# Where fourteen projection jobs stand among the eighteen lead units of a two-pass attention

**Trace summary.** One profiled execution on the slowest core, in us unless ns is written; L12 is line 12 of the kernel. 1 busy time (PEld: TensorE's weight loads), 2 busy tenths in 40 slices (PEclk: granted clock), 3 DMA queues, 4 the chain that ended last, 5 costly groups with the idle time before them and its releaser, 6 DMA issues.

```text
span 346.6 us, 7495 instructions
## 1 busy us (share of the span) xinstructions
PE 314.3 (91%) x2884; PEld 192.0 (55%) x2885; DVE 228.0 (66%) x548; ACT 194.0 (56%) x415; POOL 111.7 (32%) x203
## 2 busy tenths in 40 slices
PE   4698969999999999999967899999996899999996
PEld 1454624444444444344556667777795357766665
DVE  4979899988988898767434034322331866779665
ACT  3266549988889988867355653233345265512221
POOL 5517413244632343223556203333443211110000
PEclk9999989999999999999999999999999999999999
DMA  7859955940409005060161372000000400000101
GB/s 171 175 124 209 172 149 125 215 83 2 157 19 291 5 2 170 19 184 3 44 193 41 89 201 72 18 12 19 21 19 18 121 0 3 0 2 0 30 3 30
DMA packets 35827, 27.83 MB, mean 80 GB/s; under 512 B 5627, under 2 KB 33070, under 8 KB 35792
## 3 DMA queue, kind: packets, MB, share of 16 engines
q1 hardware_dynamic: 33622, 25.27, 29.3%
q0 software_dynamic: 1280, 1.88, 1.7%
q10 hardware_dynamic: 890, 0.20, 0.3%
HBM read 11.89 MB, written 5.26 MB: 49 GB/s over the span
## 4 chain that ended last, share of the span: by engine, by line
PE 75%; DVE 7%; ACT 7%; issue 4%; DMA 2%; POOL 1%; ACTq 1%; another core or an unknown queue 1%; SPq 0%; DVEq 0%; POOLq 0%
PE psum L1603 13%; PE psum L1797 11%; PE psum L1878 7%; PE psum L1545 4%; PE psum L1866 4%; PE psum L1569 4%; PE psum L1785 4%; DVE nmax L1144 3%; PE psum L1621 3%; PE psum L1735 2%; ACT parts L882 2%; PE psum L1981 2%; PE psum L1572 2%; PE psum L1472 1%; PE psum L1973 1%
## 5 line engine op out<-in xcount | busy, mean ns | idle before, releaser
L1144 DVE TENSOR_REDUCE nmax<-psum 128x2 f32<-128x1024 f32 (+2 forms) x88 | 102.7, 1212 | 10.5 <-PE psum L1545 6.5
L882 ACT ACTIVATE parts<-psum 128x512 f32<-128x512 f32 (+1 forms) x88 | 45.2, 568 | 8.4 <-PE psum L1569 8.0
L1797 PE MATMUL psum<-p_more,kcat 128*128 128x320 f32 (+2 forms) x160 | 40.2, 396 | 0.9 <-DVE p_more L1279 0.7
L770 POOL DMA_INDIRECT rows_back<-qcat,back_at x24 | 22.9, 952 | 50.7 <-ACT qcat L915 43.3
L1283 DVE TENSOR_TENSOR qcat<-psum,qk_r 128x320 f32<-128x320 f32 (+2 forms) x40 | 16.7, 422 | 22.0 <-ACT qk_r L923 16.6
L1797 PEld LDWEIGHTS psum<-p_more,kcat 128*128 128x128 f32 x160 | 26.1, 190 | 9.1 <-issue 0.9
L923 ACT ACTIVATE qk_r<-psum 128x320 f32<-128x320 f32 (+2 forms) x40 | 15.4, 384 | 25.7 <-PE psum L1797 21.6
L1603 PE MATMUL psum<-parts,v_aug 128*9 128x256 f32 (+1 forms) x352 | 28.2, 366 | 0.0
L1878 PE MATMUL psum<-h_t,kcat 128*128 128x512 f32 x60 | 28.1, 594 | 0.0
L1545 PE MATMUL psum<-kcat,qcat 64*128 64x512 bf16 x128 | 25.3, 394 | 2.5 <-DVE nmax L1144 2.5
L1569 PE MATMUL psum<-qcat,kcat 64*128 64x256 bf16 x256 | 24.9, 273 | 1.2 <-ACT qk L882 0.5
(11 more groups left out here) (244 smaller groups left out, 621.9 us busy)
## 6 DMA issues: line engine op xcount, KB each, us to landing
kcat<-parts SPq DMA_DIRECT2D x18, 192.0 KB, 3.9
qcat<-parts SPq DMA_DIRECT2D x24, 128.0 KB, 3.7
kcat<-ones_b SPq DMA_DIRECT2D x8, 192.0 KB, 4.9
kcat<-in_L_ffn_wi_gate_dram SPq DMA_DIRECT2D x6, 256.0 KB, 4.4
kcat<-in_L_ffn_wi_up_dram SPq DMA_DIRECT2D x6, 256.0 KB, 4.7
kcat<-in_L_ffn_wo_dram SPq DMA_DIRECT2D x6, 256.0 KB, 5.4
parts<-in_L_ffn_w_dram SPq DMA_DIRECT2D x3, 512.0 KB, 5.3
rows_in<-zeros SPq DMA_DIRECT2D x1, 1290.0 KB, 5.7
```

The lines of the kernel that those rows point to most:

```text
L770: pool.indirect_dma_start(out=rows_back[:, :], out_offset=bass.IndirectOffsetOnAxis(ap=back_at[0:m, e, t:t + 1], axis=0), in_=eo[0:m, e % ...
L882: act.activation(p_slots[u % NPT][:, 0:w], s2_bank(s2_place[u])[:, 0:w], ACT.Exp, scale=SCALE).then_inc(p_in, 1)
L1144: dve.tensor_reduce(dst[:, :, n * g:n * (g + 1)], src.rearrange("p (r q k) -> p r q k", r=PAR, q=n), AX.X, ALU.max, negate=True).then_inc( ...
L1797: ins = pe.matmul(gate_up_bank(i, m)[:, 0:end - first], w_t[e][:, m, f * P:(f + 1) * P], xs_t[:, e % 2, first:end], start=True, stop=True)
```

**Starting point.**

| what | us |
|---|---|
| median of 3 runs | 349.39 |
| lowest and highest run | 348.33, 361.37 |
| the profiled execution | 348.33 |
| its span in the trace | 346.6 |
| TensorE busy | 314.3 (91%) |
| VectorE busy | 228.0 (66%) |
| ScalarE busy | 194.0 (56%) |
| GpSimd busy | 111.7 (32%) |

**Task.**

```python
q, k, v = _heads(x @ Wq + bq), _heads(x @ Wk + bk), _heads(x @ Wv + bv)     # x is layer-normed; 16 heads of 8
att = jnp.einsum('bhqd,bhkd->bhqk', q, k) * scale                           # causal
y = jnp.einsum('bhqk,bhkd->bhqd', jax.nn.softmax(att, axis=-1), v)
qc = _heads(x @ Wcq + bcq)
kc, vc = _heads(cross_input @ Wck + bck), _heads(cross_input @ Wcv + bcv)
attc = jnp.einsum('bhqd,bhkd->bhqk', qc, kc) * scale                        # no mask
y = y + jnp.einsum('bhqk,bhkd->bhqd', jax.nn.softmax(attc, axis=-1), vc)
y = y @ Wp + bp
```

**Modification.** In the kernel before, one job stands behind each of the units 0 to 13, and none behind units 14 to 17. Now the number of jobs done before unit `u` is `min(14, u * 14 // 17)`: none stands behind units 0, 5, 11 and 17, and one behind each of the others. The order of the jobs, their banks and all that the other engines do stay. The loop that ran left-over jobs is dropped; it was empty.

```diff
             done = 0
+            def mixed_before(unit):
+
+                return min(N_TO_MIX, unit * N_TO_MIX // (LEAD - 1))
+
             while done < pass1_before(0):
                 if done == 2:
                     pe.wait_ge(consts, N_CONSTS)
                 pass1_unit(done)
-                if done < N_TO_MIX:
-                    project(N_FIRST + done)
+                for j in range(mixed_before(done), mixed_before(done + 1)):
+                    project(N_FIRST + j)
                 done += 1
-            for j in range(N_FIRST + done, len(jobs)):
-                project(j)
             wait_taken(pe, len(jobs) - 1)
```

**After the run.** Change in run time: +0.9%.

The change made the kernel slower by 0.9%: 353.17 us median over 12 executions (351.55 to 367.28), ratio to the kernel before 1.009, 95% interval 1.005 to 1.013. The forecast was 349.1 us, at most 350.5. The ratio compares the shorter executions of both kernels alone, since each also has longer ones (six of twelve of the kernel before, 355.36 to 361.37 us, and two of twelve of the change), which put the plain median of the kernel before at 354.26 us.

A forecast was written before the change was run, and what follows sets the result against it. VectorE was taken to set the lead's pace, with TensorE at most two units ahead. Smaller gaps at units 9, 10 and 17, against a new 0.2 us gap at unit 16, summed to minus 0.2 us: 349.1 us, range 347.6 to 350.5.

The forecast's parts named there:

- VectorE's gaps: Ahead of units 9 and 10 in the lead: less pressure takes 0.2 us off VectorE's idle gaps of 0.60 us.
- only a shift: From unit 17: eight reductions follow without a gap; later stages get only unit 17's shift, none or up to 0.3 us sooner.
- TensorE stays busier, the clock should hold: Behind the turn: late jobs keep TensorE at work, against a granted clock of 0.73 of full in the kernel before.
- The forecast's sum: Whole change: gains and losses in the lead sum to minus 0.2 us, under the spread of the runs.
- The unit with sixteen masks: Unit 17, behind the turn: built in 0.9 us and not 1.47, taking some 0.2 us off its gap.
- The strongest way to a slower time: Clock falls all the same; late context jobs cost about 2 us each ahead of units 14 and 16; 350.9 us.
- The mis-sized term: Start of the second pass, if the clock falls all the same: 1.5 us later.

The follow-up runs named there:

- before, meeting forced: Kernel before, jobs unmoved, GpSimd's last subtraction of batch 3 made to wait until unit 10 is taken; 361.01 to 362.46 us, ratio 1.0386.

**Why the prediction was wrong.**

**What was forecast right.** Ahead of units 9 and 10 I expected VectorE's gaps to shrink by about 0.2 us; they went from 0.41 and 0.19 to 0.17 and 0.19 us. I said that from unit 17 on only a shift would be passed down the program. That nearly holds: unit 17 came 5.7 us later, the first values product of the second pass 6.2 us, since the clock was still low in parts of 52 to 60 us, and the first weight transpose behind the attention 6.2 us.

**The step that failed: "TensorE stays busier, the clock should hold".** The granted clock of TensorE fell to half and TensorE stood idle for longer than before. The forecast said that jobs moved behind the turn of the maxima (unit 13) would keep TensorE at work there. It looked only at where the jobs arrive and not at the place that they leave. After unit 10 VectorE takes no maxima while it splits those of the first part, and in the kernel before three jobs filled that time, so that TensorE waited only 0.31 us ahead of the turn. Now two filled it and it idled 3.24 us: 1.2 us more for the context values job that had left, and 1.7 us for a hold-up of VectorE that the next paragraph tells. Then the granted clock went to 0.79, 0.50, 0.85 and 0.57 of full in the four windows from 44 to 60 us, where the kernel before had 0.73, 0.84, 1.00 and 1.00, and the second late context values job took 2.08 us in place of 1.16. The forecast's sum, 0.2 us sooner at unit 17, has 4.2 us later in its place (5.7 less 1.5 us that were there before any changed instruction). Units 14 to 17, which had followed each other in 3.9 us (43.37 to 47.25), took 6.4 (46.54 to 52.90). The unit with sixteen masks, which I had at 0.9 us, took 1.51 (51.39 to 52.90), as slow as before.

**The part that was missing: GpSimd's work moves with the jobs.** The keys of batch 3 were projected later, so ScalarE's and GpSimd's splitting of them came later too. GpSimd's last subtraction, 2.61 us long, had run beside VectorE's first small cast and ended with it (0.84 us where the same cast took 0.18 elsewhere). Now it began at 40.49 us, and VectorE's subtraction on a 128x32 tile, 0.19 us before, began at 40.56 and lasted 2.58 us. The Trainium skill, "SBUF — State Buffer", section "Who interferes with whom", says that a VectorE instruction with two inputs in SBUF and a GpSimd instruction that reads SBUF block each other, the later one for as long as the other runs; the traces agree, with 2.56 to 2.60 us in all four kernels in which the two met this way. A forecast of work that is only reordered has to follow each moved job to its last consumer.

**The main cause of the slowdown, as far as it is shown, is the fallen clock.** The time from the reduction of unit 0 to the first values product of the second pass ("the lead" in what follows) went from 28.7 to 33.4 us, and 3.5 of these 4.7 us are the clock. With twelve unread products put into TensorE's idle time ahead of the turn, and the change otherwise as it was, VectorE was still held up for 2.58 us, but both late context jobs took 1.16 us and the lead was 29.9 us, against 33.4 with the change. The hold-up lengthened TensorE's idle time, and it has a price of its own at full clock. With GpSimd's subtraction put behind VectorE's split and every job as late as in the change, TensorE idled 0.85 us, the clock held, and the time from the start of the split to unit 14 fell from 6.2 to 3.8 us: 2.4 us for the hold-up. That kernel took 29.0 us in all, of which 1.5 were lost at half clock ahead of the split. With batch 3's jobs back in their old place as well nothing was lost there and the stretch took 27.4 us. So the 4.7 us are 3.5 for the clock and 2.4 for the hold-up, less about 1.2 us that late jobs gain when neither happens.

**A rival that the runs set aside, and what the hold-up does not explain.** Late jobs ahead of units 14 to 17 are not dear in themselves: the kernel with 27.4 us has them all. And with the last five jobs caught up behind units 11 to 13, so that none stood there, the stretch still took 32.8 us. But the meeting of GpSimd and VectorE in full is not needed either: with only the values jobs late VectorE was held for 1.25 us, TensorE idled 1.92 us, the clock fell, and the stretch took 33.3 us in the profiled execution. In each of the kernels in which TensorE stood still for 1.6 us or more ahead of the turn the clock then fell, and in each with 0.85 us or less and late jobs it held. The table has the stretch in three parts, whose borders are the reduction of unit 0, the start of the split, the reduction of unit 14, and the first values product:

| kernel | idle ahead of the turn, us | context jobs behind the turn, us | to the split | to unit 14 | to the first values product | in all, us |
|---|---|---|---|---|---|---|
| before | 0.31 | none left | 13.9 | 4.3 | 10.5 | 28.7 |
| change, unread products | 0.65 | 1.16 and 1.16 | 13.6 | 6.2 | 10.1 | 29.9 |
| change, GpSimd behind the split | 0.85 | 1.16 and 1.16 | 15.2 | 3.8 | 10.1 | 29.0 |
| the same, batch 3's jobs back | 0.85 | 1.16 and 1.16 | 13.6 | 3.8 | 10.1 | 27.4 |
| jobs caught up | 1.61 | 2.08 | 14.2 | 7.9 | 10.8 | 32.8 |
| only the values jobs late | 1.92 | 2.08 and 2.08 | 13.6 | 6.1 | 13.6 | 33.3 |
| before, meeting forced | 2.02 | none left | 13.9 | 6.1 | 10.6 | 30.7 |
| the change | 3.24 | 1.16, then 2.08 | 13.6 | 6.2 | 13.6 | 33.4 |

The length of that one wait is not all that decides. After the longest, 3.24 us, the next context job still ran at full clock, and in the kernel before the clock was at 0.73 from 44 to 48 us with 0.31 us ahead of the turn, behind waits of 0.42, 1.11 and 0.74 us between its last units.

**A second place that the change empties.** The change also takes the job from behind unit 0. In the four kernels with batch 3's jobs in their old place TensorE idled 0.65 or 0.66 us ahead of the third unit and the clock was at 1.00 from 24 to 32 us. In those with the order of the change it idled 1.43 us (the clock held), 1.74 us (0.81 and 0.77, 0.5 us lost) and 1.99 us (0.76 and 0.50, 1.5 us lost); in the trace of the change itself TensorE was late already and idled 0.83 us. That this order loses the clock there more often was not tested apart.

**The slower side was named, its size was not.** The strongest way to a slower time was given as the clock falling with context jobs of about 2 us ahead of units 14 and 16 and a second pass 1.5 us later, 350.9 us. The fallen clock is the largest part of the measured outcome, but only one of the two jobs, that ahead of unit 16, took 2.08 us; the one ahead of unit 14 took 1.16. The mis-sized term is the delay, 1.5 us, which measured 4.7 us: it left out the hold-up, and it let a fallen clock act on two jobs where it acted on most products from unit 15 to beyond unit 17.

**From the lead to the end.** The lead's 4.7 us and 1.5 us of a low clock ahead of the changed part (16 to 24 us, equal code) make the 6.2 us; the stage with the weights and the routing gave back 1.3 us, for a reason that was not followed. 4.7 - 1.3 = 3.4 us is 1.0% of 349 us, and the ratio measured was 1.009; with one trace of each kernel the match may be luck.

**What stays open.** Each kernel has one trace, and the clock falls in some executions and not in others: the kernel with only the values jobs late ran in 345.91 us at a mean clock of 0.995 once and above 361 us three times. How often each idle time costs the clock was not measured. The causes are shown for the lead, and not for the whole time. With GpSimd's subtraction behind the split 4.4 of the lead's 4.7 us were won back, but the whole time stayed at a ratio of 1.0055 (0.9988 to 1.0121). With batch 3's jobs back as well the lead was 1.3 us shorter than in the kernel before, and yet the four shortest of its five executions took 349.55 to 351.02 us where the two shortest of the kernel before beside it took 347.73 and 348.35. If these few times are typical, something behind the lead takes that back. In seven of the eight traces the clock was low in parts of 180 to 212 us (0.50 from 196 to 212 us in four of them), and only in that of the kernel before it stayed at 1.00; whether this is the cause was not tried.

**What to carry to other kernels.**

Moving work on the engine that has room empties the place it leaves; before jobs are spread evenly, look for the stretches in which the pacing engine does something else (here the split of the maxima) and leave enough jobs there to keep TensorE at work. Follow each moved job to what other engines do with its result, and see what their long instructions now run beside: a 128x32 subtraction on VectorE waited 2.4 us for a 128x1280 one on GpSimd. Where the end of a program depends on whether the clock holds in a later wait, judge a change by marks in the stage that it touches, beside the whole time, and by the parts of that stage: the 4.7 us here were two losses and a gain.

**What the runs showed of the hardware that was not expected.**

- A two-input VectorE instruction from SBUF, 0.19 us alone, took 2.56 to 2.60 us whenever GpSimd's two-input instruction had begun 0.07 to 0.10 us before it, and ended with it. A small cast was held too when GpSimd's instruction had begun before it (0.84 and 1.25 us against 0.18), but one that had begun before GpSimd's instruction ran at 0.18 us. VectorE's reductions from PSUM ran beside the same GpSimd instruction at 1.22 us as ever.
- Short waits were enough to lose the clock: with TensorE idle for 0.85 us ahead of the turn the granted clock stayed at 1.00 (2.4 GHz), and behind waits of 1.61 and 1.92 us the next job ran at 1.2 GHz, 2.08 us in place of 1.16. The wait alone does not tell: behind 3.24 us the next job still took 1.16 us, and the clock fell about 1.4 us after its start. The Trainium skill, "TensorE: Matmul & The Clock Gate", section "HAM oscillation — how this bites in real kernels", describes a kernel that loses its clock in the waits for transfers between its bursts of products; the traces agree in kind, with waits for VectorE of 1.61 to 3.24 us.
- Twelve products that nobody reads, 2.75 us of work in a 3.24 us hole, saved 3.5 us of the lead.
